# First layer: the mask added by VectorE instead of TensorE, the output's remainder ahead of the scaling, and another order of prepared blocks and of the gate's end

### What is the reference?

```python
# layer 0: 32 heads of 128, 8 key/value heads, S = 1024, batch 2, fp32
q, k = rope(xn @ Wq.T), rope(xn @ Wk.T); v = xn @ Wv.T
scores = einsum('bhqd,bhkd->bhqk', q, k) / sqrt(128)
band = abs(i - j) < 128
scores = where(band, -inf, scores)          # keys near the query are left out
attn = softmax(scores); s = (attn @ v) @ Wo.T
# gate: g = silu(xn + gate(u) * (softmax over the 8 best of 128 slots) @ values)
x = x + s * g
```

### What does the change do?

The matmul that added the mask leaves the scores. `negmax` on VectorE first adds the same mask (bf16, SBUF) to the first 256 or 128 columns of the scores in PSUM, signals a new semaphore `masked`, waits for it, and then takes the maximum. In steps without an output projection, `o_lo` stands ahead of `scale`. The prepared blocks of the first group of heads and of the second stand at other steps. In the gate's end TensorE's lump 3 comes after the column product, the eight `aux` matmuls go through four banks instead of two, and lumps 4 and 5 follow them; ScalarE's copies follow suit.

```diff
@@ -262,11 +262,13 @@
             for g in range(KV0):
                 t = g * TG
                 if g == 0:
-                    out += [(1, "q", 0, 0, 1), (3, "q", 0, 1, 1), (6, "q", 0, 2, 1), (9, "q", 0, 3, 1)]
+                    out += [(2 + 3 * j, "q", 0, j, 1) for j in range(GQ)]
+                    out += [(13, "k", 1, 0, 0), (16, "q", 1, 0, 0), (18, "q", 1, 1, 0), (20, "q", 1, 2, 0), (23, "q", 1, 3, 0)]
                 else:
                     out += [(t + 2, "q", g, 1, 1), (t + 5, "q", g, 2, 1), (t + 8, "q", g, 3, 1)]
+                if 0 < g < KV0 - 1:
+                    out += [(t + 11, "k", g + 1, 0, 0)] + [(t + 14 + 3 * j, "q", g + 1, j, 0) for j in range(GQ)]
                 if g + 1 < KV0:
-                    out += [(t + 11, "k", g + 1, 0, 0)] + [(t + 14 + 3 * j, "q", g + 1, j, 0) for j in range(GQ)]
                     out += [(t + 27, "k", g + 1, 0, 1), (t + 31, "q", g + 1, 0, 1)]
             return out
 
@@ -834,23 +836,21 @@
                     last = pe.matmul(psum[:, 2 + t // 4, (t % 4) * P:(t % 4 + 1) * P], sc[:, t, :], ident[:],
                                      start=True, stop=True, is_transpose=True)
                 last.then_inc(s["eT_psum"], 1)
-                lump(3)
                 pe.wait_ge(s["gelu_out"], b + 1)
                 for t in range(NT):
                     last = pe.matmul(psum[:, O, t:t + 1], zt[:, t * P:(t + 1) * P], wu2_c[:], start=True, stop=True)
                 last.then_inc(s["learned_psum"], 1)
+                lump(3)
                 pe.wait_ge(s["eT_done"], b + 1)
 
                 def aux(t):
-                    if t >= 2:
-                        pe.wait_ge(s["g0_lin"], ONE + NT * b + t - 1)
-                    pe.matmul(bank(4 + t % 2), eT[:, t, :], auxvu[:], start=True, stop=True).then_inc(s["aux_psum"], 1)
-
-                for t in range(NT // 2):
+                    if t >= 4:
+                        pe.wait_ge(s["g0_lin"], ONE + NT * b + t - 3)
+                    pe.matmul(bank(2 + t % 4), eT[:, t, :], auxvu[:], start=True, stop=True).then_inc(s["aux_psum"], 1)
+
+                for t in range(NT):
                     aux(t)
                 lump(4)
-                for t in range(NT // 2, NT):
-                    aux(t)
                 lump(5)
 
 
@@ -867,10 +867,7 @@
                         keys = slice(part[0], part[-1] + 1, step)
                         rhs = tuple(k[:].rearrange("p a (k n) -> p (a k) n", n=P)[:, keys, :] for k in (kT_hi, kT_lo))
                         dst = psum[:, 2 * (t % 2) + bi, 0:n * P]
-                        last = hilo(pe, dst, lhs, rhs, True, bi == 1)
-                        if bi == 0:
-                            m = mask_k[:, 0 if qi > 0 else 1:1 if qi == NT - 1 else 2, :].rearrange("p a n -> p (a n)")
-                            pe.matmul(dst[:, 0:m.shape[1]], ident_b[:], m, start=False, stop=True)
+                        last = hilo(pe, dst, lhs, rhs)
                     last.then_inc(s["scores_ready"], 1)
 
                 def transposes(t):
@@ -1212,15 +1209,11 @@
                 for t in range(NT):
                     act.wait_ge(s["g0_lin"], ONE + NT * b + t + 1)
                     act.activation(ex_a[:, t, :], xn[:, t, :], ACT.Tanh, scale=0.5).then_inc(s["g0_exp"], 1)
-                    if t == 1:
+                    if t == 2:
                         q_hi(3)
-                        raw_copy(4)
-                    if t == NT - 1:
-                        q_hi(4)
-                        raw_copy(5)
-                q_hi(5)
-
-
+                raw_copy(4)
+                q_hi(4)
+                raw_copy(5)
                 def exp(t):
                     act.wait_ge(s["negmax_ready"], N0 + t + 1)
                     need(act, "t_full", 2 * (N0 + t - 2))
@@ -1268,6 +1261,8 @@
                         t_hi(t - 2)
                     if t < NS and not early:
                         exp(t)
+                    if t == 1:
+                        q_hi(PRE_LUMPS - 1)
                     if t % TG == TG - 1 and g + 1 < KV0:
                         k_hi(g + 1, 1)
                     if t - Q_HI in LUMP_AT and LUMPS[LUMP_AT[t - Q_HI]][1] == "q":
@@ -1484,7 +1479,7 @@
 
                 for t in range(NT):
                     dve.wait_ge(s["aux_psum"], NT * b + t + 1)
-                    dve.scalar_tensor_tensor(xn[:, t, :], psum[:, 4 + t % 2, :], coef[:, t:t + 1], xn[:, t, :],
+                    dve.scalar_tensor_tensor(xn[:, t, :], psum[:, 2 + t % 4, :], coef[:, t:t + 1], xn[:, t, :],
                                              ALU.mult, ALU.add).then_inc(s["g0_lin"], 1)
                     if t >= 2:
                         g0_out(t - 2)
@@ -1493,7 +1488,12 @@
                 dve.drain()
 
                 def negmax(t):
+                    qi = unit_of(t)[1]
+                    m = mask_k[:, 0 if qi > 0 else 1:1 if qi == NT - 1 else 2, :].rearrange("p a n -> p (a n)")
+                    sl = psum[:, 2 * (t % 2), 0:m.shape[1]]
                     dve.wait_ge(s["scores_ready"], N0 + t + 1)
+                    dve.tensor_tensor(sl, sl, m, ALU.add).then_inc(s["masked"], 1)
+                    dve.wait_ge(s["masked"], N0 + t + 1)
                     dve.tensor_reduce(stat[:, 0, t % 4:t % 4 + 1], psum[:, 2 * (t % 2):2 * (t % 2) + 2, :]
                                       .rearrange("p a n -> p (a n)")[:, 0:KEYS], AX.X, ALU.max, negate=True)\
                         .then_inc(s["negmax_ready"], 1)
@@ -1542,11 +1542,14 @@
                         negmax(t)
                     if t % TG == TG - 1 and g + 1 < KV0:
                         k_lo(g + 1, 0)
+                    late = oproj_at(t) is not None
+                    if part == 1 and not late:
+                        o_lo(c)
                     if 1 <= t < NS + 1:
                         scale(t - 1)
-                    if oproj_at(t) is not None:
+                    if late:
                         add_out(oproj_at(t))
-                    if part == 1:
+                    if part == 1 and late:
                         o_lo(c)
                     if v_step(t) is not None:
                         v_lo_of(v_step(t))
```

More of the change, by code:

```diff
@@ L203, in build @@
             "tabs_loaded", "w_loaded0", "w_loaded1", "w_hi_done", "w_ready", "prep_psum", "raw_ready", "swapped", "roped",
-            "q_hi_done", "q_ready", "k_hi_done", "k_ready", "v_psum", "v_hi_done", "v_evac", "scores_ready", "negmax_ready", "exp_done", "recip_ready", "scaled",
+            "q_hi_done", "q_ready", "k_hi_done", "k_ready", "v_psum", "v_hi_done", "v_evac", "scores_ready", "masked", "negmax_ready", "exp_done", "recip_ready", "scaled",
             "t_full", "t_hi_done", "t_evac", "pv_done", "o_hi_done", "o_lo_done",
```

### What did one profiled run look like?

How to read it: one execution, slowest core, us unless ns; L and a number is a source line. 1 busy time by engine, 2 the same in 40 slices (tenths; PEclk the granted TensorE clock), 3 DMA queues, 4 the chain that set the end, 5 groups by cost and what they waited for, 6 DMA issues and landing times.

```text
span 3666.9 us, 57663 instructions
## 1 busy us (share of the span) xinstructions
PE 3422.9 (93%) x21536; PEld 2736.2 (75%) x21536; DVE 2548.2 (69%) x4837; ACT 1867.4 (51%) x3842; POOL 1321.1 (36%) x1431
## 2 busy tenths in 40 slices
PE   5899999999999997999879999999999999979998
PEld 3688888888888886744347888888888888866443
DVE  4677767766776777688456777677677767767883
ACT  2455545555555553177624555555555545522774
POOL 2533333434433321334135343434333333223331
PEclk8999999999999998899979999999999999987999
DMA  4211110101111010000022110101111110100001
GB/s 155 69 30 35 30 35 24 44 22 43 30 30 38 24 64 32 12 14 17 22 90 71 27 41 24 44 18 41 35 30 35 30 35 24 58 32 12 16 16 43
DMA packets 75958, 137.03 MB, mean 37 GB/s; under 512 B 14274, under 2 KB 14788, under 8 KB 75172
## 3 DMA queue, kind: packets, MB, share of 16 engines
q1 hardware_dynamic: 73316, 128.11, 12.4%
q10 hardware_dynamic: 2368, 5.24, 0.4%
HBM read 76.29 MB, written 9.83 MB: 23 GB/s over the span
## 4 chain that ended last, share of the span: by engine, by line
PE 82%; DVE 5%; ACT 5%; issue 4%; POOL 2%; DMA 1%; POOLq 0%; SPq 0%; DVEq 0%; ACTq 0%
PE psum L233 20%; PE psum L235 19%; PE psum L234 19%; PE psum L884 10%; PE psum L1036 4%; ACT p L1310 3%; PE psum L1014 3%; PE psum L995 2%; PE psum L873 1%; PE psum L1049 1%; PE psum L1005 1%; DVE nm L1649 1%; DVE junk L1646 1%; DVE probs L1505 1%; DMA pr_x<-in_x 0%
## 5 line engine op out<-in xcount | busy, mean ns | idle before, releaser
L1514 DVE TENSOR_TENSOR pT_lo<-psum,pT_hi 128x512 fp32r<-128x512 f32 (+1 forms) x1024 | 590.4, 618 | 476.8 <-ACT pT_hi L1236 476.8
L1227 ACT ACTIVATE probs<-psum,stat 128x896 f32<-128x896 f32 x512 | 518.7, 1013 | 324.9 <-DVE stat L1497 323.0
L1236 ACT ACTIVATE pT_hi<-psum 128x512 fp32r<-128x512 f32 (+1 forms) x1024 | 500.9, 544 | 319.0 <-PE psum L884 309.3
L1497 DVE TENSOR_REDUCE stat<-psum 128x1 f32<-128x896 f32 x512 | 553.2, 1081 | 4.4 <-PE psum L235 4.2
L1505 DVE TENSOR_SCALAR probs<-probs,stat 128x896 f32<-128x896 f32 x512 | 492.0, 961 | 18.2
L233 PE MATMUL psum<-pT_hi,v_lo 128*128 128x256 f32 x1792 | 500.5, 279 | 4.1 <-issue 3.8
L235 PE MATMUL psum<-pT_hi,v_hi 128*128 128x256 f32 x1792 | 499.8, 279 | 0.0
L234 PE MATMUL psum<-pT_lo,v_hi 128*128 128x256 f32 x1792 | 498.6, 278 | 0.0
L604 POOL TENSOR_TENSOR qT_lo<-q_f,qT_hi 128x512 fp32r<-128x512 f32 x128 | 166.3, 1299 | 870.7 <-ACT qT_hi L1158 870.7
L884 PE MATMUL psum<-ident,probs 128*128 128x128 f32 x3584 | 475.1, 273 | 0.2
L233 PE MATMUL psum<-kT_hi,qT_lo 128*128 128x512 f32 (+1 forms) x1024 | 458.7, 448 | 5.3 <-ACT probs L1227 5.3
(11 more groups left out here) (229 smaller groups left out, 7035.6 us busy)
## 6 DMA issues: line engine op xcount, KB each, us to landing
swp<-raw SPq DMA_DIRECT2D x320, 128.0 KB, 2.4
w_st<-in_wq SPq DMA_DIRECT2D x64, 256.0 KB, 2.6
w_st<-in_wo SPq DMA_DIRECT2D x64, 256.0 KB, 2.6
pr_x<-in_x SPq DMA_DIRECT2D x1, 4096.0 KB, 14.0
xn<-in_x ACTq DMA_DIRECT2D x2, 2048.0 KB, 9.1
w_st<-in_wk SPq DMA_DIRECT2D x16, 256.0 KB, 2.6
w_st<-in_wv SPq DMA_DIRECT2D x16, 256.0 KB, 2.6
g_scratch<-xn SPq DMA_DIRECT2D x2, 2048.0 KB, 8.2
```

The source lines that it names most:

```text
L1227: act.activation(probs[:, t % 3, :], psum[:, 2 * (t % 2):2 * (t % 2) + 2, :] .rearrange("p a n -> p (a n)")[:, 0:KEYS], ACT.Exp, bias=stat ...
L1236: act.activation(pT_hi[:, (t // 2) % 2, 4 * k:4 * k + n, (t % 2) * P:(t % 2 + 1) * P], psum[:, TA + k, 0:n * P].rearrange("p (k n) -> p k ...
L1497: dve.tensor_reduce(stat[:, 0, t % 4:t % 4 + 1], psum[:, 2 * (t % 2):2 * (t % 2) + 2, :] .rearrange("p a n -> p (a n)")[:, 0:KEYS], AX.X, ...
L1514: dve.tensor_tensor(pT_lo[dst], psum[:, TA + k, 0:n * P].rearrange("p (k n) -> p k n", k=n), pT_hi[dst].bitcast(F), ALU.subtract).then_inc ...
```

### How long did it take before?

| what | before |
|---|---|
| median of 3 runs | 3670.72 us |
| profiled execution, its own time | 3668.66 us |
| span of its profile | 3666.9 us |
| granted TensorE clock, mean | 0.963 |
| TensorE busy | 3422.9 us (93%), 21536 matmuls |
| VectorE busy | 2548.2 us (69%) |
| ScalarE busy | 1867.4 us (51%) |
| GpSimd busy | 1321.1 us (36%) |
| chain that ended last | TensorE 82%, VectorE 5%, ScalarE 5%, issue 4% |

### What did the forecast say?

The prediction took TensorE to set the pace in the first layer's units, as long as VectorE keeps up. From 3671 us it took 70 for the matmul, added 15 for waits and took 4 for the gate: 3612 us, range 3590 to 3655.

### Did it help?

The edit saved 1.6% of the run time.

The changed kernel took 3612.26 us (median of 4 runs, 3607.25 to 3613.75) against 3671.24 us for the kernel before (median of 4 runs, 3667.02 to 3672.57): a ratio of 0.9839, with a 95% interval of 0.9827 to 0.9852. The time fell by 59 us. The profiled execution took 3612.48 us, its span is 3610.7 us, its granted clock 0.963, as before.

What follows compares the result with a forecast made beforehand.

Steps and rivals of the forecast that it cites:

- the mask's matmul: First-layer units: TensorE sheds one per unit, 0.15 us at 256 columns, 0.10 at 128; 512 units give about 70 us.
- the price of VectorE's addition: Units: one more VectorE operation each, hidden in long steps; in short steps TensorE's transposes sometimes wait for remainders, costing 15 us.
- the early remainder: VectorE's steps: the output's remainder ahead of the scaling frees its bank earlier and pays for part of the addition.
- The rival that the prediction named: Units: scores-to-next-scores chain grows 0.42 us; if VectorE sets half the steps, over 90 us of waits, about 3690 us; slower 0.09.
- The new order at the gate's end: Gate's end: lump 3 in TensorE's 4.5 us wait and four aux banks gain about 2 us a batch, 4 in all.
- The moved blocks: Prepared blocks placed at other steps: counted as nothing.

### Why the prediction came true in its sum, and which of its terms did not

The kernel went from 3671.2 to 3612.3 us. The main cause: TensorE sets the pace in the 512 attention units, and the mask's matmul took 0.13 us of it in each, 67 us in all. The prediction had about 70 us, from the distances between starts of matmuls: 0.15 us for masks of 256 columns and 0.10 for those of 128. Both cost the same 0.13 us, so two small misses partly cancel. With the mask left out altogether the kernel was 56 us faster (3615.0 us), since 10 us of new waits came up.

The second cause, as large, is that those 67 us could be kept only with the output's remainder ahead of the scaling. That remainder is the low part of the attention's output, which VectorE writes and for which TensorE's next product with v and its output projection wait. With the mask alone moved to VectorE the kernel took 3664.7 us, 6 us less than before; with the mask moved and the remainder early it took 3611.0 us. The early remainder alone, without the mask's move, took 3665.7 us.

The step that failed is the price of VectorE's addition, and where it would be paid. The prediction said 15 us, for transposes that now and then wait in short steps for the remainders of the transposed probabilities; in long steps, with a prepared block or an output projection, the addition was to hide, and the early remainder was a small help within the 15. With the mask moved and the old order the addition costs 50 us (3664.7 against 3615.0 without any mask). No transpose waits there. TensorE waits ahead of the products with v, 37.8 us instead of 4.1, and ahead of the output projections, 18.1 us instead of 4.6 for the output's remainder; and 24 of the 52 waits ahead of products with v stand in steps with a prepared block, which comes behind that product. So long steps did not hide it.

In the new order little of the price is left. Put on top of the early remainder, the mask's move took the kernel from 3665.7 to 3611.0 us, 55 of the 67 us; TensorE's waits grew by 5 us (43.3 to 48.2), and where the other 7 went is not shown. Less the 5 us that the early remainder gives alone, the addition and the remainder together cost 7 us, for which the prediction had 15. That this is near is luck: the help that it counted as small is worth 54 us once the mask has moved.

The rival that the prediction named, about 3690 us by a chain from scores to mask, maximum, exponential and next scores, did not come. The waits of the scores for exponentials are two of some 2.5 us, at the start of the two batches, in the kernel before and in the changed one:

```profile
PE psum L233 <- ACT probs L1227: 5.3, 2, 2.7
```

```profile
PE psum L233 <- ACT probs L1220: 4.8, 2, 2.4
```

The danger was real but lay on another wait, and with the mask alone moved it ate nearly all of the gain without turning it.

The new order at the gate's end was to give 4 us, from TensorE's wait of 4.5 us a batch for the banks of the `aux` matmuls. It cost some 7 us, and 4.2 us of that wait stayed. Putting it back as it was gave 3604.5 us against 3612.3 (the intervals overlap), and the profile shows the first maximum 4.0 us earlier in the first batch and 3.1 us in the second. The prediction looked at TensorE's wait for its banks and overlooked ScalarE's order: the gate's first Tanh stands behind the copy of lump 3 (one of the prepared blocks), and with lump 3 moved behind the column product, VectorE waits 5.2 us for that Tanh. With the two Tanh put ahead of that copy, that wait is gone, the first maxima start 2.5 and 3.7 us earlier, and the kernel took 3598.1 us. The Trainium skill, page "TensorE: Matmul & The Clock Gate", section "Architectural detail: the array is 16× 32×32, not 1× 128×128", says that ScalarE and VectorE take their queues strictly in order. The trace agrees: a Tanh whose input was ready from about 98.8 us started at 104.09 us, right behind the copy.

The moved blocks were counted as nothing. All of the change but the gate's end took 3604.5 us, without the moved blocks 3611.0 us; that difference of 6 us lies within the spread of the runs (3601.3 to 3613.5 and 3605.6 to 3613.5), and what the blocks do was not tried alone. In the traces they take away 5.1 us of TensorE's waits for ScalarE's copies and bring 5.4 us of waits ahead of the transposes for the remainders of the transposed probabilities, the wait that the prediction had expected of the mask's addition.

So the sum came out by errors that cancel: 67 instead of 70 us for the matmul, 7 instead of 15 for the addition with the early remainder, 7 lost instead of 4 gained at the gate, and for the blocks up to 6 us, which the spread doesn't tell from nothing.

### What carries over to other kernels?

When work goes from the engine that sets the pace to one that is 70% busy, the share doesn't tell whether it hides: find, in the shortest steps, what the pacing engine waits for from the other one, and where the new work stands ahead of it. Here an addition of 0.42 us ahead of a remainder that TensorE's next product waits for ate 61 of the 67 us that the matmul gave (3671.1 to 3664.7 us), and 12 of them once the remainder stood ahead of the scaling (3665.7 to 3611.0 us). In an order of work it also matters what stands behind the wait: a long block behind it covers nothing. When one engine's block is moved later, look at what stands behind its evacuation in the in-order list of the evacuating engine.

### What did the runs show of the hardware?

A mask matmul of 128 bf16 columns between two fp32r groups of scores cost 0.13 us of TensorE, as much as one of 256 columns. The addition in place in PSUM took 421 ns for 256 columns and 288 ns for 128, so half the width saved only 32%. The maximum over 896 columns right behind an addition in place took 1090 to 1094 ns, where the kernel before had 1074 to 1092 ns with a median of 1082. A TensorE wait for a signal of VectorE showed as "issue" ahead of the products with v, in 52 cases, and ended 0.10 us after VectorE's operation.
